# Two float32r parts instead of three bf16 parts in an attention kernel, with two heads in the two row halves of TensorE

**Profiler page.** The page is one execution under the profiler, slowest core; times in us unless marked ns, Lnnn a source line. Parts: engine busy times, 40 slices in busy tenths (PEclk is TensorE's granted clock), DMA queues, the critical chain, the costliest instruction groups (busy, mean ns, idle before and its releaser), DMA issues. The chain is left out here.

```text
span 1435.5 us, 25803 instructions
## 1 busy us (share of the span) xinstructions
PE 1179.2 (82%) x6290; PEld 542.2 (38%) x6291; DVE 931.9 (65%) x1927; ACT 693.8 (48%) x1419; POOL 438.3 (31%) x458
## 2 busy tenths in 40 slices
PE   5699999989998998998999998997963675999600
PEld 3133323323333332332333333322862554777500
DVE  4688777776886876876787687860747232544366
ACT  1056656655665665665665565675311121333213
POOL 4312303313133131330322313200211663555443
PEclk9589999999999999999999999998975798999855
DMA  2433041340331414214035032811448784444297
GB/s 96 100 45 69 18 90 32 48 95 11 61 79 27 68 33 70 56 27 90 28 45 101 12 61 71 251 75 40 127 125 278 226 269 153 150 149 129 92 336 248
DMA packets 103817, 146.32 MB, mean 102 GB/s; under 512 B 11840, under 2 KB 91328, under 8 KB 100672
## 3 DMA queue, kind: packets, MB, share of 16 engines
q1 hardware_dynamic: 90304, 111.96, 32.7%
q0 software_dynamic: 9216, 29.44, 5.5%
q10 hardware_dynamic: 4224, 4.19, 0.9%
HBM read 90.69 MB, written 54.60 MB: 101 GB/s over the span
## 5 line engine op out<-in xcount | busy, mean ns | idle before, releaser
L472 DVE TENSOR_REDUCE halfmax<-rowmax_ps 128x1 f32<-128x512 f32 x1024 | 635.4, 682 | 214.3 <-PE rowmax_ps L294 213.8
L437 ACT ACTIVATE probs<-scores_ps 128x512 f32<-128x512 f32 x1024 | 531.3, 608 | 355.7 <-PE scores_ps L305 324.2
L294 PE MATMUL rowmax_ps<-k_st,q_st 96*128 96x512 bf16 x1024 | 402.3, 394 | 33.4 <-DMA q_st<-parts_dram 17.1
L305 PE MATMUL scores_ps<-q_st,k_st 98*128 98x512 bf16 x1024 | 390.1, 385 | 35.3 <-ACT probs L437 25.5
L317 PE MATMUL acc_ps<-probs,v_sb 128*32 128x512 f32 x2048 | 277.2, 614 | 0.1
L305 PEld LDWEIGHTS scores_ps<-q_st,k_st 98*128 98x128 bf16 x1024 | 100.0, 98 | 298.1 <-ACT probs L437 178.2
L294 PEld LDWEIGHTS rowmax_ps<-k_st,q_st 96*128 96x128 bf16 x1024 | 100.6, 98 | 170.2 <-DVE halfmax L472 76.9
L556 POOL TENSOR_TENSOR term_c<-raw,cos_sb 128x512 f32<-128x512 f32 x31 | 39.4, 1271 | 315.7 <-DVE swapped L466 315.7
L1154 PE MATMUL gate_up_ps<-weights,rows_t 128*128 x448 | 122.0, 397 | 4.2 <-DVE rows_t L1212 2.4
L1107 POOL DMA_INDIRECT out_dram<-result,result_row x80 | 77.1, 964 | 71.2 <-ACT result L1200 33.9
L1218 DVE TENSOR_TENSOR hidden<-gate_up_ps,gate 128x128 f32<-128x128 f32 x112 | 32.7, 292 | 95.2 <-ACT gate L1186 95.2
(11 more groups left out here) (125 smaller groups left out, 1001.0 us busy)
## 6 DMA issues: line engine op xcount, KB each, us to landing
parts_dram<-part SPq DMA_DIRECT2D x192, 64.0 KB
k_st<-parts_dram SPq DMA_DIRECT2D x96, 128.0 KB, 4.6
q_st<-parts_dram SPq DMA_DIRECT2D x96, 128.0 KB, 7.6
rows_dram<-blank POOLq DMA_DIRECT2D x16, 642.5 KB, 3.7
rows<-rows_dram SPq DMA_DIRECT2D x20, 514.0 KB, 3.7
xt_sb<-in_x_t SPq DMA_DIRECT2D x9, 1024.0 KB, 6.8
to_scatter<-rows_dram SPq DMA_DIRECT2D x16, 512.0 KB, 6.1
routed<-out_dram SPq DMA_DIRECT2D x16, 512.0 KB, 8.9
```

The source lines that it names most:

```text
L294: nc.tensor.matmul(rowmax_ps[r % BANKS][:, :], q_st[par][0:ROWS, qt // 4, g, qt % 4 * P:(qt % 4 + 1) * P], k_st[par][0:ROWS, g, kh * HALF: ...
L305: nc.tensor.matmul(scores_ps[i % BANKS][:, :], k_st[par][:, g, s % KT * P:(s % KT + 1) * P], q_st[par][:, s // KT, g, :], start=True, stop ...
L437: nc.scalar.activation(probs[vs % 2][:, g, :], scores_ps[(vs * HG + g) % BANKS][:, :], ACT.Exp, scale=SCALE).then_inc(probs_ready, EXP_COUNT)
L472: nc.vector.tensor_reduce(halfmax[:, qt % 4, g, kh:kh + 1], rowmax_ps[r % BANKS][:, :], AX.X, ALU.max, negate=True).then_inc(rowmax_read, 1)
```

**Timings so far.**

| | before |
|---|---|
| time, median of 3 runs | 1428.65 us (1428.43 to 1437.03) |
| span of the profiled execution | 1435.5 us, mean granted clock 0.909 |
| PE busy | 1179.2 us, 82% |
| DVE busy | 931.9 us, 65% |
| ACT busy | 693.8 us, 48% |
| 400 to 800 us (attention): PE, DVE, ACT busy | 373.2, 299.6, 244.4 us of 400 |
| granted clock from 400 to 800 us | 0.98 |

**Computes.**

```python
qkv = (x @ w_qkv).reshape(Bc, Lc, 3, H, HD)
q, k, v = (qkv[:, :, 0], qkv[:, :, 1], qkv[:, :, 2])
q = rope(jnp.transpose(q, (0, 2, 1, 3)), Lc)
k = rope(jnp.transpose(k, (0, 2, 1, 3)), Lc)
v = jnp.transpose(v, (0, 2, 1, 3))
att = jnp.einsum('bhqd,bhkd->bhqk', q, k) * scale
att = jax.nn.softmax(att, axis=-1)
out = jnp.einsum('bhqk,bhkd->bhqd', att, v)
...
x = _layernorm(x + attention @ w_proj)
x = _layernorm(x + experts(x))
```

**Change tried.** Queries and keys are split in two float32r parts, so that three products (48 rows) are stacked instead of six. With two rows for the maxima a stack has 50 rows, and heads 0 and 1 of the four lie in partitions from 0, heads 2 and 3 in partitions from 64. The loops visit the heads in the order 0, 2, 1, 3, and issue two score matmuls and then two maxima matmuls, of different halves each. The transfers into the stacks go per half; the transpose of the maxima is a float32 one of 128 columns.

```diff
-PARTS = 3
-SLOTS = 6
-Q_SLOT = [0, 0, 1, 0, 1, 2]
-K_SLOT = [0, 1, 0, 2, 1, 0]
+PARTS = 2
+SLOTS = 3
+Q_SLOT = [0, 0, 1]
+K_SLOT = [0, 1, 0]
 ROWS = SLOTS * HD
+BAND = 64
+TURN = [0, 2, 1, 3]
...
-        q_st = [sb(f"q_st{p}", [ROWS + M_ROWS, 2, HG, HALF], BF16) for p in range(2)]
-        k_st = [sb(f"k_st{p}", [ROWS + M_ROWS, HG, L], BF16) for p in range(2)]
+        q_st = [sb(f"q_st{p}", [P, 2, HG // 2, HALF]) for p in range(2)]
+        k_st = [sb(f"k_st{p}", [P, HG // 2, L]) for p in range(2)]
...
                 for slot in range(SLOTS):
-                    sp.dma_start(k_st[par][slot * HD:(slot + 1) * HD, :, :].rearrange("d h t -> d (h t)"),
-                                 parts_dram[v, 1, K_SLOT[slot]].rearrange("d a h t -> d (a h t)")).then_inc(k_loaded, 16)
+                    for band in range(2):
+                        at = band * BAND + slot * HD
+                        sp.dma_start(k_st[par][at:at + HD, :, :].rearrange("d h t -> d (h t)"),
+                                     parts_dram[v, 1, K_SLOT[slot]].rearrange("d a h t -> d (a h t)")
+                                     [:, band * HG * HALF:(band + 1) * HG * HALF]).then_inc(k_loaded, 16)
...
                 for r in range(M_ROWS):
-                    sp.dma_start(q_st[par][ROWS + r:ROWS + r + 1, h, :, :].rearrange("o g (q t) -> o (g q) t", t=P),
-                                 negmax_t[r * HG * 4:(r + 1) * HG * 4, :]).then_inc(negmax_placed, 16)
+                    for band in range(2):
+                        at = band * BAND + ROWS + r
+                        sp.dma_start(q_st[par][at:at + 1, h, :, :].rearrange("o g (q t) -> o (g q) t", t=P),
+                                     negmax_t[r * HG * 4 + band * 8:r * HG * 4 + (band + 1) * 8, :]).then_inc(negmax_placed, 16)
...
-                nc.tensor.transpose(misc_bf[0:M_ROWS * HG * 4, 0:P], negmax_parts[:, :, :, :].rearrange("p r g q -> p (r g q)"),
-                                    eye_b[:, :]).then_inc(negmax_turned, 1)
+                nc.tensor.transpose(misc_ps[:, 0:P], negmax_parts[:, :], eye_f[:, :]).then_inc(negmax_turned, 1)
...
-                qt, g, kh = r // 8, r % 8 // 2, r % 2
+                qt, g, kh = r // 8, TURN[r % 8 // 4 * 2 + r % 2], r % 4 // 2
+                at = g // 2 * BAND
...
-                nc.tensor.matmul(rowmax_ps[r % BANKS][:, :], q_st[par][0:ROWS, qt // 4, g, qt % 4 * P:(qt % 4 + 1) * P],
-                                 k_st[par][0:ROWS, g, kh * HALF:(kh + 1) * HALF], start=True, stop=True)\
+                nc.tensor.matmul(rowmax_ps[r % BANKS][:, :], q_st[par][at:at + ROWS, qt // 4, g % 2, qt % 4 * P:(qt % 4 + 1) * P].bitcast(F32R),
+                                 k_st[par][at:at + ROWS, g % 2, kh * HALF:(kh + 1) * HALF].bitcast(F32R), start=True, stop=True)\
                     .then_inc(rowmax_ready, 1)
...
-                nc.tensor.matmul(scores_ps[i % BANKS][:, :], k_st[par][:, g, s % KT * P:(s % KT + 1) * P],
-                                 q_st[par][:, s // KT, g, :], start=True, stop=True).then_inc(scores_ready, 1)
+                nc.tensor.matmul(scores_ps[i % BANKS][:, :], k_st[par][at:at + ROWS + M_ROWS, g % 2, s % KT * P:(s % KT + 1) * P].bitcast(F32R),
+                                 q_st[par][at:at + ROWS + M_ROWS, s // KT, g % 2, :].bitcast(F32R), start=True, stop=True).then_inc(scores_ready, 1)
...
-                    for g in range(HG):
+                    for n in range(0, HG, 2):
                         if exists:
-                            scores(v, vpar, vs, g, first=at_start)
+                            scores(v, vpar, vs, n, first=at_start)
+                            scores(v, vpar, vs, n + 1, first=at_start)
                         if more:
-                            rowmax_scores(w, wpar, ws, g, first=opening)
+                            rowmax_scores(w, wpar, ws, n, first=opening)
+                            rowmax_scores(w, wpar, ws, n + 1, first=opening)
...
-                nc.gpsimd.tensor_tensor(rest[:, :], roped[:, h, :], part[0][:, h, :], ALU.subtract).then_inc(mid_done, 1)
-                nc.gpsimd.tensor_tensor(part[1][:, h, :], roped[:, h, :], part[0][:, h, :], ALU.subtract).then_inc(mid_done, 1)
-                pool.wait_ge(mid_done, pool_halves(v, h, 2))
-                nc.gpsimd.tensor_tensor(part[2][:, h, :], rest[:, :], part[1][:, h, :], ALU.subtract).then_inc(lo_done, 1)
+                nc.gpsimd.tensor_tensor(part[1][:, h, :].bitcast(F32R), roped[:, h, :], part[0][:, h, :], ALU.subtract).then_inc(lo_done, 1)
```

More of the change, by code:

```diff
@@ L45 @@
 BF16 = mybir.dt.bfloat16
+F32R = mybir.dt.float32r
 I32 = mybir.dt.int32
@@ L79, in attention @@
         misc_ps = ps("misc_ps", [P, HALF])
-        misc_bf = misc_ps[:, :].bitcast(BF16)
         eye_f = sb("eye_f", [P, P])
-        eye_b = sb("eye_b", [P, P], BF16)
         cos_sb = sb("cos_sb", [P, L])
@@ L94, in attention @@
         roped = sb("roped", [P, 2, HALF])
-        rest = sb("rest", [P, HALF])
-        part = [sb(f"part{n}", [P, 2, HALF], BF16) for n in range(PARTS)]
+        part = [sb(f"part{n}", [P, 2, HALF]) for n in range(PARTS)]
         v_raw = sb("v_raw", [P, KT, HG, HD])
         v_sb = [sb(f"v_sb{p}", [P, KT, HG, VW]) for p in range(2)]
-        q_st = [sb(f"q_st{p}", [ROWS + M_ROWS, 2, HG, HALF], BF16) for p in range(2)]
-        k_st = [sb(f"k_st{p}", [ROWS + M_ROWS, HG, L], BF16) for p in range(2)]
+        q_st = [sb(f"q_st{p}", [P, 2, HG // 2, HALF]) for p in range(2)]
+        k_st = [sb(f"k_st{p}", [P, HG // 2, L]) for p in range(2)]
         probs = [sb(f"probs{p}", [P, HG, HALF]) for p in range(2)]
@@ L103, in attention @@
         negmax = sb("negmax", [P, HG, 4])
-        negmax_parts = sb("negmax_parts", [P, M_ROWS, HG, 4], BF16)
-        negmax_t = sb("negmax_t", [M_ROWS * HG * 4, P], BF16)
+        negmax_parts = sb("negmax_parts", [P, P])
+        negmax_t = sb("negmax_t", [M_ROWS * HG * 4, P])
         acc_sb = sb("acc_sb", [P, HALF])
@@ L129, in attention @@
         hi_done = sem("hi_done")
-        mid_done = sem("mid_done")
         lo_done = sem("lo_done")
@@ L206, in load_stacks @@
                 for slot in range(SLOTS):
-                    sp.dma_start(k_st[par][slot * HD:(slot + 1) * HD, :, :].rearrange("d h t -> d (h t)"),
-                                 parts_dram[v, 1, K_SLOT[slot]].rearrange("d a h t -> d (a h t)")).then_inc(k_loaded, 16)
+                    for band in range(2):
[3 more added lines that the diff above has]
+                                     [:, band * HG * HALF:(band + 1) * HG * HALF]).then_inc(k_loaded, 16)
                 for slot in range(SLOTS):
-                    sp.dma_start(q_st[par][slot * HD:(slot + 1) * HD, :, :, :].rearrange("d a h t -> d (a h t)"),
-                                 parts_dram[v, 0, Q_SLOT[slot]].rearrange("d a h t -> d (a h t)")).then_inc(q_loaded, 16)
+                    for band in range(2):
+                        at = band * BAND + slot * HD
+                        sp.dma_start(q_st[par][at:at + HD, :, :, :],
+                                     parts_dram[v, 0, Q_SLOT[slot]][:, :, band * (HG // 2):(band + 1) * (HG // 2), :]).then_inc(q_loaded, 16)
             def place_negmax(v, par, h):
@@ L248, in _ @@
             write_parts(0, 0)
+            sp.wait_ge(ones_set, 2)
             load_stacks(0, 0)
@@ L286, in rowmax_scores @@
                 if m == 0 and n == 0:
-                    pe.wait_ge(k_loaded, (v + 1) * (SLOTS * 16))
-                    pe.wait_ge(q_loaded, (v + 1) * (SLOTS * 16))
+                    pe.wait_ge(k_loaded, (v + 1) * (2 * SLOTS * 16))
+                    pe.wait_ge(q_loaded, (v + 1) * (2 * SLOTS * 16))
                 r = 4 * m + n
-                qt, g, kh = r // 8, r % 8 // 2, r % 2
+                qt, g, kh = r // 8, TURN[r % 8 // 4 * 2 + r % 2], r % 4 // 2
+                at = g // 2 * BAND
@@ L296, in rowmax_scores, with scores @@
                     .then_inc(rowmax_ready, 1)
[L298 to L301, removed]
+            def scores(v, par, s, n, first=False):
+                g = TURN[n]
+                at = g // 2 * BAND
+                if s % KT == 0 and n == 0:
+                    pe.wait_ge(negmax_placed, (v * 2 + (s // KT + 1)) * (2 * M_ROWS * 16))
+                i = s * HG + n
@@ L414, in part_hi @@
                     act.wait_ge(parts_out[h], v * (2 * PARTS * 16))
-                nc.scalar.copy(part[0][:, h, :], roped[:, h, :]).then_inc(hi_done, 1)
+                nc.scalar.copy(part[0][:, h, :].bitcast(F32R), roped[:, h, :]).then_inc(hi_done, 1)
             def copy_acc(v, h):
@@ L436, in unit @@
                                 act.wait_ge(pv_done, step - 1)
-                            nc.scalar.activation(probs[vs % 2][:, g, :], scores_ps[(vs * HG + g) % BANKS][:, :], ACT.Exp,
+                            nc.scalar.activation(probs[vs % 2][:, TURN[g], :], scores_ps[(vs * HG + g) % BANKS][:, :], ACT.Exp,
```

(19 more changed lines are left out.)

**Predicted.** TensorE was taken to set the pace before the change and VectorE to bind after it. From 1429 us, 136 came off for shorter steps and 25 went back for loads and transfers: about 1318 us, range 1255 to 1430.

**Effect.** Slower: a run takes 2.2% more time than it did.

The changed kernel takes 1465.75 us (median of 4 runs, 1457.75 to 1466.51) against 1431.47 us for the kernel before on the same chip. The ratio is 1.0216, with a 95% interval of 1.018 to 1.0252: slower by about 2%, where 8% faster had been forecast. (The ratio is taken over all the runs; it is not the quotient of the two medians.)

The account below looks back on a forecast made before the run.

Parts of the forecast that it names:

- TensorE sets the pace before the change: Attention step: eight bf16 matmuls (1.75 us) and four value matmuls (1.07 us) fill its 2.89 us; VectorE and ScalarE have slack.
- a float32r matmul streams about as fast as a bf16 one and that the halves run together: Score and maxima matmuls: if this holds, four pairs take about 0.9 us instead of 1.75 for eight matmuls.
- TensorE's step falls to about 2.0 us. VectorE then binds: ordinary steps fall to about 2.5 us: Attention steps: the shorter steps save some 8.5 us per unit of 16 steps, 136 us over 16 units.
- The 140.0 us of VectorE's waiting: VectorE's wait for tiles of the maxima pass between 300 and 900 us, taken as the cap on the gain.
- The 25 us set aside for loads and transfers: Added back for float32 weight loads (199 ns against 98) and for four maxima transfers into the stacks instead of two.
- GpSimd's two dropped subtractions off the path: Dropping two of GpSimd's three subtractions was counted as no gain in time.
- The way to a slower kernel that was given: Halves not side by side, each float32r load showing 0.10 us: some 207 us more, about 1635; slower by over 1% had chance 0.19.

Follow-up runs that it names:

- the alternate order: The changed kernel with score and maxima matmuls issued in turn again, each such neighbour in the other row half: 1431.06 us, ratio 1.0018 to the kernel before.

**Why the prediction was wrong.**

The main cause of the measured outcome: the time that float32r halves save on TensorE goes into waiting for PSUM banks, and the new order of issue makes this wait longer than the matmuls it replaces. Scores and maxima have three banks each and a step makes four tiles of each. So the fourth score matmul waits until ScalarE has read the first tile, the last maxima matmul waits until VectorE has read the first maxima tile, and the value matmuls, 1.0 us that nothing else of TensorE's overlaps, come after both. In the kernel before, eight bf16 matmuls 0.22 us apart filled that time: the last maxima matmul started at 1.53 us into the step while VectorE had read its bank by 1.33. In the changed kernel the first maxima matmul starts behind a pair of scores, at 0.34 us instead of 0.22, VectorE reads from 0.77 to 1.46, the load of the last maxima matmul starts at 1.51, and the values at 1.94 instead of 1.84. An ordinary step (one without a projection or a transpose) went from 2.84 to 2.94 us.

A second wait ends almost as late: the last maxima matmul lies in the row half of the fourth score and follows it by 0.34 us. In the first two steps of a unit, where ScalarE is the later reader, the values start 0.67 us after the fourth score; by this the values of an ordinary step, whose fourth score starts at 1.23, could not have started before about 1.90 even with VectorE out of the way (an estimate).

The number that shows it: with only the order put back to score, maxima, score, maxima, neighbours in opposite halves, the same float32r matmuls took 1431.06 us, 1.0018 of the kernel before (0.9967 to 1.0069), against 1.0216 as changed. The order of pairs alone, put into the bf16 kernel, cost 1.28%: there the last maxima matmul waits for VectorE alone. And when half of ScalarE's and VectorE's reading was left out, the changed kernel fell from 1465.75 to 1394.06 us, the kernel before only from 1431.54 to 1416.80; an ordinary step fell from 2.94 to 2.68 us in the one and stayed at 2.84 in the other. Not all of the 34 us is shown to be this wait: in the traces 13.1 us of the loss lie ahead of the second unit, where TensorE's granted clock was at 0.50 for longer.

Point by point:

- That TensorE sets the pace before the change, with eight matmuls 0.22 us apart and 1.07 us of values, was right: with half of the reading left out its ordinary step stayed at 2.84 us.
- That a float32r matmul streams about as fast as a bf16 one and that the halves run together was right: two scores start together and are over after 0.50 us, and the next pair follows 0.34 us after the first. Float32r matmuls with one half to themselves start 0.23 us apart, bf16 ones 0.22. TensorE was busy for 534.2 us between 300 and 900 us, against 561.1 before.
- The step that failed is "TensorE's step falls to about 2.0 us. VectorE then binds: ordinary steps fall to about 2.5 us". It added up each engine's work and took the longest sum for the step. The engines take turns instead: score or maxima matmul, reader, bank free, last matmul, values, next step. That chain is 2.94 us in the changed kernel, 2.73 in the alternate order, and neither TensorE's 2.0 nor VectorE's 2.48 is its length. The 140.0 us of VectorE's waiting, which the prediction took for the most that could be gained, became 151.8.
- The 25 us set aside for loads and transfers was aimed at the wrong place. The longer load, 187 ns against 98, shows after each wait: ScalarE begins 0.58 us after the first score matmul instead of 0.47. In the last unit, where no maxima are made and their order can't matter, an ordinary step takes 2.66 us instead of 2.45. The four transfers of the maxima instead of two led to no wait between 300 and 900 us, where before there were 9.8 us. Not in the sum was the transpose of the maxima in float32: the two steps that hold one went from 2.88 to 3.19 us, 0.21 more than the ordinary steps' 0.10.
- Calling GpSimd's two dropped subtractions off the path was wrong, in the change's favour; the last section has the numbers.
- The way to a slower kernel that was given, no concurrency of the halves and every longer load in sight, 1635 us, is not what happened.

The Trainium skill says in "TensorEngine Tiling (Array Packing)", section "PSUM Bottleneck", that tiling speeds up TensorE but not the evacuation of PSUM, which may become the bottleneck after a fourfold speedup. The trace agrees that the readers of PSUM bind, here with two row halves, but not by their throughput: VectorE is busy for 436.5 us of the 600 between 300 and 900. What binds is the time from a tile's matmul to the release of its bank.

What stays open: how much of the 2.2% is the longer load and the float32 transpose and how much the order together with the halves, since in the changed kernel they act on one chain; how much of the gain of the order put back is VectorE's earlier start and how much the last maxima matmul's place in the other half, since it changed both; whether the longer stretch at the low clock in the opening is due to the change; and what the halves alone bring, since no run kept the float32r matmuls from running side by side.

**What to carry to other kernels.**

Before speeding up an engine, follow one bank once around: first matmul, reader, release, the matmul that waits for it, and what stands behind that in program order; the loop's length, not the busiest engine's sum, bounds the step. When fewer or faster matmuls no longer cover a reader's time, start the tile whose reader ends last first, and put matmuls that can run side by side on tiles of different readers. Two matmuls that each wait for a reader are better off in different halves: the second followed the first by 0.09 us there, by 0.34 in the same half. Leaving half of a reader's work out is a cheap test of which of the two bounds a step.

**What had not been expected of the hardware.**

VectorE's minimum over 128x16 elements, a small operation, by its tile (min, median and max ns); first the kernel before, then the changed one:

```profile
L478 DVE TENSOR_TENSOR negmax<-halfmax x32: 184/188/1151, 68.5 to 959.5; 128x16 f32<-128x16 f32 x32
```

```profile
L489 DVE TENSOR_TENSOR negmax<-halfmax x32: 184/188/190, 75.4 to 983.4; 128x16 f32<-128x16 f32 x32
```

It runs twice in each unit. In fourteen of the sixteen units before, one of the two took 1.15 us, and each time one of GpSimd's subtractions (of a line that the change drops) had begun 0.05 us earlier and ended 0.04 us ahead of it; where no subtraction of GpSimd ran, it took 0.19 us. Two other kernels bear this out: in the kernel before with the order of pairs the subtraction had begun 0.34 us earlier and the minimum took 0.86 us, and in the kernel before with half of the reading left out 0.90 us earlier and 0.30 us; it ended 0.04 us behind the subtraction in both. The step that holds it went from 4.10 to 3.19 us with the change, some 0.9 us in each unit. No run took the subtraction out alone.

Two matmuls in different row halves started together even where the program had a matmul of the first one's half between them: when scores and maxima of a step went first to one half and then to the other, two score matmuls still started within 0.02 us of each other, and the two maxima 0.34 us later. Which of the later scores went ahead the records do not name; by the halves it is the third of the step. The semaphore that counts finished scores still rose in program order: at 0.51, 0.99, 1.26 and 1.75 us into the step, although two of the scores were over by 0.51 in the records; the one that ran early was counted behind the maxima matmuls that stand before it.
